# Gathered rows added ahead of even score tiles, and a part of the first choices' rows gathered and added beside the second choices' experts

## The diff under test

Four things change; the arithmetic per tile and choice stays the same.

- In `dve_pairs` the call of `CB` in even steps moves from behind the step's scores to ahead of them (A1 and A2).
- POOL's loop in `pool_pairs` starts at step -9 and gathers tile s + 9 in step s.
- F1's first choices of tiles 0 to 23 (`EARLY`) are gathered in `pool_sparse`, behind the last scatter, once the first eight stores have landed. Gather t uses buffer t % 8 and waits for the add of tile t - 8. DVE adds them in `dve_sparse`, four tiles behind each output from expert 10 on (`dve_first`), and counts them in a new semaphore `f_c0`.
- In A2 `pool_gather` and `dve_combine` then handle the second choice alone for tiles 0 to 23 (`choices_of`) and both for tiles 24 to 31; POOL waits for the last early add before its first gather there.

```diff
+EARLY = 24
...
+        def choices_of(F, t):
+
+            return (1,) if F == "F1" and t < EARLY else (0, 1)
+
+        def fetch_of(F, v, c):
+
+            if F == "F0":
+                return v // 2
+            return EARLY // 8 + (v // 2 if c else (v - EARLY // 2) // 2)
...
         def dve_combine(d, F, v):
 
-            for c in range(2):
+            for c in choices_of(F, 2 * v):
...
-                    d.wait_ge(gathered[n], F, v // 2)
-                    d.after(d.n - 1 if c else d.n)
+                    d.wait_ge(gathered[n], F, fetch_of(F, v, c))
+                    d.after(d.n - 1 if c and 0 in choices_of(F, 2 * v) else d.n)
...
+        def dve_first(d, t):
+
+            d.wait_ge(gathered[t % 8], "F1", t // 8)
+            V.scalar_tensor_tensor(X[:, t, :], gb[t % 8], gt[:, t, 0:1], X[:, t, :], ALU.mult, ALU.add).then_inc(*f_c0.up)
...
+                if s % 2 == 0 and pending and pair(s // 2 + 3) and not (pending == "F0" and s // 2 + 3 < HALF // 2):
+                    CB(s // 2 + 3)
                 if tile(s):
                     SC(s)
...
-                if s % 2 == 0 and pending and pair(s // 2 + 3) and not (pending == "F0" and s // 2 + 3 < HALF // 2):
-                    CB(s // 2 + 3)
...
                 down(i)
+                if i >= 10:
+                    for t in range((i - 10) * EARLY // 6, (i - 9) * EARLY // 6):
+                        dve_first(d, t)
...
             g.wait_ge(b_cb, stage, v - 2)
-            for c in range(2):
+            if L == "F1":
+                g.wait_ge(f_c0, L, EARLY - 1)
+            for c in choices_of(L, t):
...
-            for s in range(-8, NT + 7):
-                if pending == "F0" and s + 8 == HALF:
+            for s in range(-9, NT + 7):
+                if pending == "F0" and s + 9 == HALF:
...
-                if pending and tile(s + 8) and not (pending == "F0" and s + 8 < HALF):
-                    pool_gather(g, pending, L, s + 8)
+                if pending and tile(s + 9) and not (pending == "F0" and s + 9 < HALF):
+                    pool_gather(g, pending, L, s + 9)
...
                     pool_scatter(g, L, t, c, h)
+            for i in range(2):
+                g.wait_ge(stored[i], L, 3)
+            for h in range(3):
+                g.wait_ge(f_gt, L, h)
+            for t in range(EARLY):
+                g.wait_ge(f_c0, L, t - 8)
+                G.indirect_dma_start(gb[t % 8], None, SP[L][1][0:128 + 8 * RANGE, :],
+                                     bass.IndirectOffsetOnAxis(ap=idxG[:, t, 0:1], axis=0)).then_inc(*gathered[t % 8].up)
```

More of the change, by code:

```diff
@@ L249, in build @@
         stored = [sig(f"stored{i}", 16, F0=NGF // 2, F1=8, F3=NG3 // 2) for i in range(2)]
-        gathered = [sig(f"gathered{i}", 16, F0=8, F1=8, F3=4) for i in range(8)]
+        gathered = [sig(f"gathered{i}", 16, F0=8, F1=EARLY // 8 + (8 if i % 4 >= 2 else (NT - EARLY) // 4), F3=4) for i in range(8)]
+        f_c0 = sig("f_c0", F1=EARLY)
         sent = sig("sent", 16, F3=8)
```

## The computation

```python
x = x + L0_xattn(layernorm(x), ctx)        # A0
x = x + L0_ffn(layernorm(x))               # F0: 8 experts, two chosen per token
x = x + L1_xattn(layernorm(x), ctx)        # A1
x = x + L1_ffn(layernorm(x))               # F1: 8 experts, two chosen per token
x = x + L2_xattn(layernorm(x), ctx, mask)  # A2
x = x + L2_ffn(layernorm(x))               # F2: a quantised linear layer
x = x + L3_xattn(layernorm(x), ctx)        # A3
x = x + L3_ffn(layernorm(x))               # F3: one nearest expert per token
```

```python
for c in range(2):                         # first choices, then second choices
    ...
    y = y + ytok * (prb * keep)[:, None]   # ytok: row of the expert's output
```

## The kernel as it stood

| | us |
|---|---|
| median of three runs | 1380.73 |
| profiled execution, whole | 1382.43 |
| its span, first to last instruction | 1380.5 |
| PE, DVE, ACT, POOL busy in the span | 1145.5, 936.5, 775.4, 769.5 |

### Profiler output for the unedited kernel

The page is one execution under the profiler, slowest core; times in us unless marked ns, Lnnn a source line. Parts: engine busy times, 40 slices in busy tenths (PEclk is TensorE's granted clock), DMA queues, the critical chain, the costliest instruction groups (busy, mean ns, idle before and its releaser), DMA issues.

```text
span 1380.5 us, 31204 instructions
## 1 busy us (share of the span) xinstructions
PE 1145.5 (83%) x11651; PEld 911.0 (66%) x11651; DVE 936.5 (68%) x2225; ACT 775.4 (56%) x1651; POOL 769.5 (56%) x792
## 2 busy tenths in 40 slices
PE   5999886999978998782995889986789999876991
PEld 4777665999956766561884667765667777664661
DVE  6998862401269999963333799999778888863552
ACT  3777554767767767541221577774256777754340
POOL 3666474544327888377604787741355666453444
PEclk9999885999986556655998799997799999975996
DMA  9910001333251111002323000003000000001333
GB/s 325 302 39 2 1 27 59 94 97 98 84 160 37 44 35 50 1 24 72 104 65 77 28 27 25 24 1 93 1 1 2 2 1 2 2 24 38 98 91 111
DMA packets 98181, 81.75 MB, mean 59 GB/s; under 512 B 8560, under 2 KB 87536, under 8 KB 97904
## 3 DMA queue, kind: packets, MB, share of 16 engines
q1 hardware_dynamic: 87792, 58.76, 14.6%
q0 software_dynamic: 10240, 20.99, 4.9%
HBM read 45.24 MB, written 34.47 MB: 58 GB/s over the span
## 4 chain that ended last, share of the span: by engine, by line
PE 47%; DVE 27%; POOL 12%; issue 8%; ACT 4%; DMA 2%; SPq 0%; POOLq 0%; ACTq 0%; DVEq 0%
POOL F_xbuf L2526 6%; PE bP L565 5%; PE bS L556 3%; PE bS L646 3%; PE bP L951 3%; PE b L670 3%; DVE X L1565 3%; PE bP L659 3%; DVE uni L1762 2%; POOL uni L2392 2%; DVE uni L1752 2%; DVE mx L1764 2%; DVE rt L100 2%; PE bS L787 2%; PE bP L796 2%
## 5 line engine op out<-in xcount | busy, mean ns | idle before, releaser
L2392 POOL TENSOR_TENSOR uni<-uni,mx 128x1024 f32<-128x1024 f32 x96 | 183.1, 1907 | 144.0 <-DVE mx L1766 90.8
L2526 POOL DMA_INDIRECT F_xbuf<-XA,idxS x160 | 156.5, 978 | 95.9 <-issue 41.7
L2342 POOL DMA_INDIRECT gb<-F_ybuf,idxG x128 | 126.2, 986 | 117.2 <-DMA F_ybuf<-uni 53.9
L646 PE MATMUL bS<-uni,Qx 64*64 64x256 f32 x1536 | 130.3, 464 | 23.4 <-ACT uni L1107 12.8
L659 PE MATMUL bP<-k_ident,uni 128*128 128x128 f32 x768 | 129.5, 324 | 21.0 <-ACT uni L1148 20.4
L1148 ACT ACTIVATE uni<-uni 128x1024 f32<-128x1024 f32 x96 | 101.3, 1055 | 70.9 <-POOL uni L2392 70.1
L670 PE MATMUL b<-Vall,uni 128*64 128x18 f32 x3072 | 127.8, 229 | 8.5 <-ACT uni L1154 3.9
L670 PEld LDWEIGHTS b<-Vall,uni 128*64 128x64 f32 x3072 | 118.6, 162 | 20.9 <-issue 11.9
L659 PEld LDWEIGHTS bP<-k_ident,uni 128*128 128x128 f32 x768 | 108.5, 169 | 26.0 <-ACT uni L1148 24.4
L1154 ACT ACTIVATE uni<-bP 128x512 f32<-128x512 f32 x192 | 105.7, 592 | 28.9 <-PE bP L659 27.2
L646 PEld LDWEIGHTS bS<-uni,Qx 64*64 64x64 f32 x1536 | 57.9, 157 | 64.1 <-issue 30.8
(11 more groups left out here) (325 smaller groups left out, 2926.6 us busy)
## 6 DMA issues: line engine op xcount, KB each, us to landing
uni<-F_xbuf SPq DMA_DIRECT2D x28, 256.0 KB, 3.7
F_ybuf<-uni SPq DMA_DIRECT2D x28, 256.0 KB, 2.4
F_xbuf<-zero SPq DMA_DIRECT2D x1, 4992.0 KB, 16.6
uni<-ctx_dram SPq DMA_DIRECT2D x32, 128.0 KB, 2.8
F_xbuf<-zero SPq DMA_DIRECT2D x1, 2944.0 KB, 13.7
F_xbuf<-zero SPq DMA_DIRECT2D x1, 2688.0 KB, 21.1
uni<-F_xbuf SPq DMA_DIRECT2D x16, 168.0 KB, 2.5
F_ybuf<-uni SPq DMA_DIRECT2D x16, 168.0 KB, 2.1
```

The lines of the kernel that those rows point to most:

```text
L646: ins = T.matmul(o, pQx[v % 2][e][rows_, 128 * i + 64 * b:128 * i + 64 * b + 64], kx[rows_, :, tk], start=True, stop=True)
L2342: G.indirect_dma_start(gb[n], None, rows_, bass.IndirectOffsetOnAxis(ap=idxG[:, t, c:c + 1], axis=0)).then_inc(*gathered[n].up)
L2392: g.raises(G.tensor_tensor(s3, s3, mx3[t % 3][:, :].unsqueeze(2).to_broadcast([128, 16, 64]), ALU.subtract), b_sb, L, t)
L2526: G.indirect_dma_start(SP[L][0], bass.IndirectOffsetOnAxis(ap=idxS[:, t, c:c + 1], axis=0), XA[:, t, :], None).then_inc(*scat[c if L == "F ...
```

## Measured

Faster: a run takes 1.6% less time than it did.

The changed kernel takes 1358.66 us (median of 4 runs, 1356.73 to 1361.32) against 1380.3 before: ratio 0.9841, 95% interval 0.9822 to 0.9859. The forecast was 1354, its range 1341 to 1369. The execution profiled took 1359.67 (its span 1357.8), 22.76 less than the 1382.43 of the one before.

A forecast was written before the change was run, and what follows sets the result against it. No engine bounds the whole: DVE sets A1's pairs, TensorE F1, POOL the start of A2. 1382.43 - 4.9 - 0 - 8.2 - 13.4 = 1355.9, the runs' median 1.70 lower, so 1354 us, range 1341 to 1369.

The forecast's parts named there:

- case A: Whole kernel: the forecast itself, 1354 us, its own range 1348 to 1361; chance 0.50.
- A1: 4.9 for the new order: Second attention layer: adds moved ahead of even tiles' scores run free, 1.65 in pairs at 0.50 plus 3.3 elsewhere.
- ninth group: A1's last group of four moved adds: up to 1.65 us, with half taken.
- Lead of nine: Loops of A1 and A2: each tile's gathers issued one step sooner, costed at nothing.
- F1: 0: Experts: 24 early gathers and adds fit into POOL's and DVE's idle time, gain 0; loss at most 8.3 us.
- cover of 2.91: F1: DVE's wait before each expert output, into which each group's 1.4 us of adds fits.
- Start of A2: Third attention layer's start: ten gathers instead of eighteen before the first subtraction, 756.8 instead of 765.0, 8.2 us gained.
- Loop of A2: Third attention layer's 11 pairs: TensorE next at 9.49, 9.8 taken instead of 11.0 a pair, 13.4 us gained.
- rival C: A1 and A2: the stall moves to lines 1762 and 1726, A1 gains 0, A2's loop 6.7; 1366 us; chance 0.27.
- B: A1 and A2: TensorE's clock rises to the upper level, DVE alone sets A1's pairs; 1340 us; chance 0.15.
- D: F1: late gathers make DVE hold back evacuation, TensorE idles at the lower level, +31; 1385 us; chance 0.03.
- E: Nothing to measure: POOL's A2 start held by the last early add, A1 and loop only move stalls; 1380 us; chance 0.05.

The follow-up runs named there:

- e1: Kernel before with only the new order: adds of gathered rows ahead of even tiles' scores; median 1373.65 us, ratio 0.9962.
- e3: Changed kernel with the adds put back behind the even tile's scores, lead nine and early first choices kept; median 1369.79 us, ratio 0.993.
- e4: Changed kernel with a gather lead of eight instead of nine; median 1362.92 us, ratio 0.9877.
- e2: Kernel before with only the early first choices of 24 tiles gathered and added in F1, lead eight; median 1362.49 us, ratio 0.9888.
- e6: Changed kernel with 14 of 16 products of weights and values left out for tiles 14 to 31 of A1; 1362.42 us, ratio 0.9878.
- e7: Changed kernel with the mask's load split, all but the first 8 tiles' quarter waiting for tile 3's rows; 1362.0 us, ratio 0.9867.
- e10: Changed kernel with the mask's load split, its large part waiting for tile 9's rows; 1365.81 us, ratio 0.9884.
- e5: Changed kernel with A1's four adds a pair cut to two on 8 of 128 columns; 1360.42 us, ratio 0.9847.
- e9: The changed kernel run once more, unaltered; 1360.09 us, ratio 0.9852.
- e11: Changed kernel with F2's scaling in steps 18 to 25 of A2 run two in each even step instead of one per step; 1359.8 us, ratio 0.985.
- e8: Changed kernel without the four scaling instructions of F2's first two blocks in A2's last four pairs, small fills instead; 1356.98 us, ratio 0.9843.

## Looking back

### Why the prediction was right or wrong

The time lies 4.7 us above the forecast, inside the range of case A. The mechanism held; two terms of the sum were mis-sized, the lead's and that of A2's last four pairs, and some 4 us that no step had made up for half of what was missing, which was luck.

*A1: 4.9 for the new order.* Up to A2's first gather the order gained 4.8 (e1), 4.1 (the changed kernel against e3) and 3.7 (e4 against e2), so the term held, but not by its parts. Adds of 1.3 and pairs of 13.4 at 0.50 came as written. Pairs with some upper level were put near 12.5; they took 12.95 to 13.73. There the stall moved in part: DVE's busy time fell by 9.1 in eight pairs (106.41 to 97.30) instead of 13.2, and in e6 DVE needs 12.94 with the moved stall and 12.08 without. The ninth group gave 1.5 (e1, tiles 6 to 8 and 24 to 26) where half of 1.65 was put.

*Lead of nine: 0.* This term failed. The lead took 1.7 (changed kernel against e4) and 2.1 (e3 against e2) up to A2's first gather, so that the stretch gained 2.8 for 4.9, and at the start of A2 another 1.1 without the new order (15.82 for 14.68). The working asked whether rows come in time, and not what gathers at another place do to POOL and DVE.

*F1: 0.* Held; the cover of 2.91 became 2.62, and A2's first gather waits for the last store, not for an add.

*Start of A2: 8.2.* Measured 7.5, by the queue as followed: first subtraction at 17.14 (16 to 17 was said), the late first rows are the mask's (e7, e10). The working's 746.6 + 6 x 1.29 + 3 x 0.88 is 757.0 and not 756; POOL was ready 15.6 behind its first gather, and DVE's scores set the start. That A2's new order costs 1.3 (changed kernel against e3; 2.3 with the lead of eight) was in the steps and not priced by itself.

*Loop of A2: 13.4, measured 8.5.* This is the step that failed by most, and only for its last four pairs. Seven pairs took 9.66, TensorE's 9.49 and little more. For the last four the text took the same 9.8, though only "the last four lose 1.65" stood behind it: it set DVE's mean over 11 pairs (10.47) where the last four have 10.7 (42.86 in four, above), and they keep all four adds. F2's scaling runs there on DVE, and the stall that left the adds went to it: rival C's mechanism, in the stretch where the forecast didn't look for it. Loss 5.9; the other pairs were 1.0 better.

*Two gains that no step had.* From the first subtraction to tile 3, 2.9, and behind tile 25, 1.3: TensorE at the upper level sooner. e5 and e6, with the same code there, took 32.3 and 33.0 from first gather to tile 3, not 28.4. The changed kernel's profiled time holds some 4 us of this; in e9 the first gain came again and the second did not. Without them the time would have been near 1363, outside the 1348 to 1361 of case A.

*The rivals.* B did not come: in A1 TensorE ran 40 us without a pause at 0.50. By the Trainium skill ("TensorE: Matmul & The Clock Gate", What's actually happening) activity releases the throttle; these rows do not agree. In tiles 3 to 25 of A2 the clock did stand at 1.00, but the pairs took 9.66 and 11.28, not 9.4. C's stall came in A2's last four pairs and in part of A1. D and E are out: 5.17 stayed, and the early choices alone gained 15.

### What to carry to other kernels

Cut a loop by what else runs in its steps before giving all its pairs one price: an engine's mean over a loop hides the pairs in which another stage's work is threaded in. When an instruction is moved out of another engine's way, look for the next one that will stand there, however small; here the gain lasted where TensorE became the bound, in seven pairs. Price an instruction that only moves earlier as well: the lead was put at nothing and cost 1.7 to 2.1. A wait taken out ahead of TensorE is not time gained until its clock is known: here two correct savings (the mask, the shorter DVE) were given back at the lower level in the executions profiled.

### What the hardware showed that I had not expected

- A stall moves to instructions of any size: a TENSOR_SCALAR on 128x2 took 1.78 us beside POOL's subtraction (0.17 free). The adds, TENSOR_SCALAR and TENSOR_TENSOR stalled; TENSOR_REDUCE did not: all 96 row maxima took 1219 to 1222 ns in every kernel. Few of them lie beside a subtraction at all; one that does from end to end (kernel before) took 1.22 too. The Trainium skill ("SBUF — State Buffer", Who interferes with whom) says that tensor_scalar can take the shared port pair and that tensor_reduce never contends; the traces agree. The rows of e11, then of the kernel before:

```profile
847.93 1.91 POOL L2414 TENSOR_TENSOR uni<-uni,mx 128x1024 f32<-128x1024 f32 x1
848.09 1.78 DVE L1741 TENSOR_SCALAR lnp<-lnp 128x2 f32<-128x2 f32 x1
```

```profile
765.00 1.90 POOL L2392 TENSOR_TENSOR uni<-uni,mx 128x1024 f32<-128x1024 f32 x1
765.27 1.22 DVE L1766 TENSOR_REDUCE mx<-uni 128x16 f32<-128x1024 f32 x1
```

- TensorE's level is not decided by the code of a stretch alone. The same start of A2 took 28.2 to 28.4 us to tile 3 in four profiles (changed, e9, which is the same kernel, e8 and e11) and 32.3 and 33.0 in two others (e5, e6), which differ from the changed kernel only in A1. What decides it stays open.
- A load on one queue delays gathers on another: beside the mask's load the first add comes 5.2 us behind the first gather, without its larger part 2.5.
